# A recurrence stage whose transposed inputs all go ahead of the gates into the long buffer, half of them normalised by VectorE

### What does this kernel compute?

```python
x = x + 0.5 * _L0_ffn_ref(_layernorm(x), ...)
x = x + _L0_attn_ref(_layernorm(x), a_param, w_in, w_a)     # the recurrence
...
def _reference_tuple_inner(x, a_param, w_in, w_a):          # C = 8.0
    gate_x = jax.nn.sigmoid(block_diag_linear(x, w_in))
    gate_a = jax.nn.sigmoid(block_diag_linear(x, w_a))
    log_a = -C * jax.nn.softplus(a_param) * gate_a
    a = jnp.exp(log_a)
    multiplier = jnp.sqrt(1.0 - jnp.exp(2.0 * log_a))
    b = multiplier * (gate_x * x)
    y = linear_scan(a, b)                                   # y[t] = a[t] * y[t-1] + b[t], along 2048 tokens
```

### What was edited?

GpSimd now normalises only the odd chunks of the recurrence, with the same code as in the feed-forward layer, and VectorE the even ones (`normaliser`, four operations per chunk). VectorE copies each turned chunk to its place in `big_c` instead of to the ring `xt`; the gate matmuls read it there, and the gating works in place. TensorE turns chunks 5, 6 and 7 ahead of the gates of chunk 4, and VectorE's order of normalising, copying and gating for the first row is written out by hand; no copy stands in the loop of the recurrence any more.

```diff
@@ GpSimd: the recurrence keeps the odd chunks
             def normalise(s):
 
-                pool.wait_ge(sem("norm_ready", s), REP[s] + 1)
-                for i in range(0, CHUNKS // 2):
-                    for par in range(2):
-                        normalised(s, 2 * i + par, par)
-
-            def ffn(s):
-                C0, N0 = counted(s)
+                C0 = counted(s)[0]
                 pool.wait_ge(sem("norm_ready", s), REP[s] + 1)
                 for c in range(1, CHUNKS, 2):
                     pool.wait_ge(sem("xt_done", s), free(C0 + c))
...
+            def ffn(s):
+                C0, N0 = counted(s)
+                normalise(s)
@@ TensorE
+            def turned(s):
+
+                C0 = counted(s)[0]
+
+                def run(c, par):
+
+                    pe.wait_ge(sem(("xn_even", "xn_odd")[c % 2], s), C0 // 2 + c // 2 + 1)
+                    pe.wait_ge(sem("xt_copied", s), free(C0 + c))
+                    for t in range(CT):
+                        last = nc.tensor.transpose(bank(par)[:, t * P:(t + 1) * P], xn[:, par, t, :], ident[:, :])
+                    last.then_inc(sem("xt_done", s), 1)
+                return run
...
-                def gates(c, par, ahead):
-                    if ahead:
-                        ahead(c + 1, 1 - par)
-
+                def gates(c):
+
+                    tok = slice(CHUNK * c, CHUNK * (c + 1))
                     pe.wait_ge(sem("xt_copied", s), after(C0 + c))
                     pe.wait_ge(sem("tx_done", s), free(C0 + c))
-                    nc.tensor.matmul(bank(2 + par)[:, :], w_gx[:, :], xt[:, par, :], start=True, stop=True).then_inc(sem("gx_done", s), 1)
+                    nc.tensor.matmul(bank(2 + c % 2)[:, :], w_gx[:, :], big_c[:, tok], start=True, stop=True).then_inc(sem("gx_done", s), 1)
                     pe.wait_ge(sem("ta_done", s), free(C0 + c))
-                    nc.tensor.matmul(bank(4 + par)[:, :], w_ga[:, :], xt[:, par, :], start=True, stop=True).then_inc(sem("ga_done", s), 1)
+                    nc.tensor.matmul(bank(4 + c % 2)[:, :], w_ga[:, :], big_c[:, tok], start=True, stop=True).then_inc(sem("ga_done", s), 1)
...
-                ahead(0, 0)
-                for i in range(0, per_row // 2):
-                    for par in range(2):
-                        gates(2 * i + par, par, ahead)
-
-                gates(per_row, 0, ahead)
+                to_xt(0, 0)
+                for c in range(per_row):
+                    to_xt(c + 1, (c + 1) % 2)
+                    gates(c)
                 for c in range(per_row + 1, CHUNKS):
-                    gates(c, c % 2, ahead if c + 1 < CHUNKS else None)
+                    to_xt(c, c % 2)
+                gates(per_row)
+                for c in range(per_row + 1, CHUNKS):
+                    gates(c)
                     back(c - per_row - 1, (c - 1) % 2)
@@ VectorE
+            def normaliser(s):
...
+                def run(c):
+
+                    dve.wait_ge(sem("norm_ready", s), REP[s] + 1)
+                    dve.wait_ge(sem("xt_done", s), free(C0 + c))
+                    for t in range(CT):
+                        n = CT * c + t
+                        last = v.tensor_scalar(xn[:, 0, t, :], X[:, n, :], mean[:, n:n + 1], rstd[:, n:n + 1], ALU.subtract, ALU.mult)
+                    last.then_inc(sem("xn_even", s), 1)
+                return run
...
-                def copy(c, par):
+                def copy(c):
 
                     dve.wait_ge(sem("xt_done", s), after(C0 + c))
-                    dve.wait_ge(sem("ga_done", s), free(C0 + c))
-                    dve.wait_ge(sem("bx_done", s), free(C0 + c))
-                    v.tensor_copy(xt[:, par, :], bank(par)).then_inc(sem("xt_copied", s), 1)
-
-                def gated(c, par):
-
+                    v.tensor_copy(big_c[:, CHUNK * c:CHUNK * (c + 1)], bank(c % 2)).then_inc(sem("xt_copied", s), 1)
+
+                def gated(c):
+
+                    tok = slice(CHUNK * c, CHUNK * (c + 1))
                     dve.wait_ge(sem("tx_done", s), after(C0 + c))
-                    dve.wait_ge(sem("xt_copied", s), after(C0 + c))
-                    v.scalar_tensor_tensor(big_c[:, bass.ds(CHUNK * c, CHUNK)], tx_s[:, par, :], 1.0, xt[:, par, :],
-                                           ALU.add, ALU.mult).then_inc(sem("bx_done", s), 1)
+                    dve.wait_ge(sem("ga_done", s), after(C0 + c))
+                    v.scalar_tensor_tensor(big_c[:, tok], tx_s[:, c % 2, :], 1.0, big_c[:, tok], ALU.add, ALU.mult).then_inc(sem("bx_done", s), 1)
...
-                copy(0, 0)
-                for i in range(0, per_row // 2):
-                    for par in range(2):
-                        copy(2 * i + par + 1, 1 - par)
-                        gated(2 * i + par, par)
-
-
+                normal = normaliser(s)
+                normal(0)
+                normal(2)
+                copy(0)
+                copy(1)
+                normal(4)
+                copy(2)
+                normal(6)
+                copy(3)
+                copy(4)
+                gated(0)
+                copy(5)
+                copy(6)
+                gated(1)
+                copy(7)
+                gated(2)
+                gated(3)
                 for c in range(CHUNKS):
                     if c < per_row:
-                        if c + 1 < per_row:
-                            copy(per_row + c + 1, (c + 1) % 2)
-                        gated(per_row + c, c % 2)
+                        gated(per_row + c)
                     recur(c)
                     if c:
                         add(c - 1)
```

More of the change, by code:

```diff
@@ L585, in transposes @@
                 return run
-            def xn_transposes(s, count=CT):
-                return transposes(s, lambda par, t: xn[:, par, t, :], "xn_ready", "xt_done", "xt_copied", 0, P, count, D)
+            def turned(s):
[7 more added lines that the diff above has]
+                return run
             def ffn(s):
@@ L605, in project @@
                                      start=True, stop=True).then_inc(sem("u_done", s), 1)
[L607 to L613, removed]
+                to_xt = turned(s)
                 chunk_loop(CHUNKS // 2, to_xt, project)
@@ L697, in recurrence @@
                 pe.wait_ge(sem("bd_loaded"), 16 * 2 * LRU_HEADS)
-                def gates(c, par, ahead):
-                    if ahead:
-                        ahead(c + 1, 1 - par)
+                def gates(c):
+                    tok = slice(CHUNK * c, CHUNK * (c + 1))
                     pe.wait_ge(sem("xt_copied", s), after(C0 + c))
                     pe.wait_ge(sem("tx_done", s), free(C0 + c))
-                    nc.tensor.matmul(bank(2 + par)[:, :], w_gx[:, :], xt[:, par, :], start=True, stop=True).then_inc(sem("gx_done", s), 1)
+                    nc.tensor.matmul(bank(2 + c % 2)[:, :], w_gx[:, :], big_c[:, tok], start=True, stop=True).then_inc(sem("gx_done", s), 1)
                     pe.wait_ge(sem("ta_done", s), free(C0 + c))
-                    nc.tensor.matmul(bank(4 + par)[:, :], w_ga[:, :], xt[:, par, :], start=True, stop=True).then_inc(sem("ga_done", s), 1)
-                ahead = xn_transposes(s)
+                    nc.tensor.matmul(bank(4 + c % 2)[:, :], w_ga[:, :], big_c[:, tok], start=True, stop=True).then_inc(sem("ga_done", s), 1)
+                to_xt = turned(s)
                 back = transposes(s, lambda par, t: y_s[:, par, t * P:(t + 1) * P], "y_ready", "yt_done", "x_added", 6, P, CT, P)
                 per_row = T // CHUNK
-                ahead(0, 0)
-                for i in range(0, per_row // 2):
-                    for par in range(2):
-                        gates(2 * i + par, par, ahead)
-                gates(per_row, 0, ahead)
+                to_xt(0, 0)
+                for c in range(per_row):
+                    to_xt(c + 1, (c + 1) % 2)
+                    gates(c)
                 for c in range(per_row + 1, CHUNKS):
-                    gates(c, c % 2, ahead if c + 1 < CHUNKS else None)
+                    to_xt(c, c % 2)
+                gates(per_row)
+                for c in range(per_row + 1, CHUNKS):
+                    gates(c)
                     back(c - per_row - 1, (c - 1) % 2)
@@ L1379, in ffn @@
                 norm(s)
[L1381 to L1388, removed]
                 def sort(c):
```

### Where does the old version spend its time?

The page is one execution under the profiler, slowest core; times in us unless marked ns, Lnnn a source line. Parts: engine busy times, 40 slices in busy tenths (PEclk is TensorE's granted clock), DMA queues, the critical chain, the costliest instruction groups (busy, mean ns, idle before and its releaser), DMA issues.

```text
span 1169.4 us, 15705 instructions
## 1 busy us (share of the span) xinstructions
PE 975.0 (83%) x5186; PEld 763.3 (65%) x5186; DVE 803.8 (69%) x2283; ACT 493.0 (42%) x1067; POOL 381.0 (33%) x422
## 2 busy tenths in 40 slices
PE   2539764559699999899999967759999989999995
PEld 1427433337599999576676654449999957667664
DVE  4776677667688989664566248958988966456623
ACT  2437491447345555433323314424555543332330
POOL 1526631128566665100000026636666510000000
PEclk9878785769799999899999979979999999999997
DMA  6000000000000000000000000000000000000002
GB/s 222 1 0 1 1 0 1 1 0 1 1 1 2 1 1 1 1 1 1 2 1 1 1 1 1 1 1 1 1 2 1 1 1 1 1 1 1 1 1 72
DMA packets 6336, 9.58 MB, mean 8 GB/s; under 512 B 624, under 2 KB 4720, under 8 KB 6000
## 3 DMA queue, kind: packets, MB, share of 16 engines
q1 hardware_dynamic: 6256, 8.58, 2.3%
HBM read 6.48 MB, written 2.10 MB: 7 GB/s over the span
## 4 chain that ended last, share of the span: by engine, by line
PE 53%; issue 26%; DVE 14%; ACT 5%; POOL 1%; DMA 0%; DVEq 0%; ACTq 0%
PE PS L753 21%; PE PS L880 5%; PE PS L846 5%; PE PS L648 2%; PE PS L678 2%; PE PS L735 2%; PE PS L810 2%; DVE xn L1387 1%; PE PS L834 1%; PE PS L918 1%; PE PS L872 1%; PE PS L835 1%; PE PS L599 1%; DVE acc L1630 1%; PE PS L663 1%
## 5 line engine op out<-in xcount | busy, mean ns | idle before, releaser
L1157 ACT ACTIVATE prod<-PS,gate_s 128x192 f32<-128x192 f32 x384 | 140.4, 418 | 123.4 <-PE PS L753 119.0
L1630 DVE SCALAR_TENSOR_TENSOR acc<-PS,gate_s,acc 128x192 f32<-128x192 f32 x512 | 187.5, 404 | 6.7 <-PE PS L753 5.0
L753 PE MATMUL PS<-wqkv_h,xt_h 128*128 128x384 f32 x512 | 180.7, 353 | 2.8 <-ACT prod L1157 2.8
L753 PE MATMUL PS<-wqkv_h,xt_l 128*128 128x384 f32 x512 | 172.6, 337 | 0.0
L753 PE MATMUL PS<-wqkv_l,xt_h 128*128 128x384 f32 x512 | 172.4, 337 | 0.0
L1198 ACT ACTIVATE p_t<-PS 128x512 f32<-128x512 f32 (+3 forms) x160 | 84.1, 532 | 201.3 <-PE PS L837 121.3
L1699 DVE TENSOR_TENSOR mx_s<-PS,att_t 128x512 f32<-128x512 f32 x128 | 87.3, 687 | 96.3 <-PE PS L872 83.1
L880 PEld LDWEIGHTS PS<-late,mx_s 128*128 128x128 f32 x1024 | 135.1, 195 | 26.9 <-issue 20.8
L846 PE MATMUL PS<-p_t,qkv 128*65 128x512 f32 (+3 forms) x320 | 142.6, 531 | 0.0
L880 PE MATMUL PS<-late,mx_s 128*128 128x128 f32 x1024 | 139.1, 280 | 1.2 <-DVE X L1707 1.2
L1666 DVE TENSOR_REDUCE row_max<-PS 128x1 f32<-128x512 f32 (+3 forms) x160 | 94.3, 608 | 45.6 <-PE PS L810 32.0
(11 more groups left out here) (251 smaller groups left out, 1874.0 us busy)
## 6 DMA issues: line engine op xcount, KB each, us to landing
out_dram<-X SPq DMA_DIRECT2D x1, 2048.0 KB, 8.7
raw<-wqkv_dram SPq DMA_DIRECT2D x1, 1536.0 KB, 7.3
late<-late_dram SPq DMA_DIRECT2D x1, 1088.0 KB, 9.6
raw<-split_dram SPq DMA_DIRECT2D x1, 896.0 KB, 9.1
early<-early_dram SPq DMA_DIRECT2D x1, 745.5 KB, 4.1
w_gx<-w_in_dram SPq DMA_DIRECT2D x8, 1.0 KB, 4.0
w_ga<-w_a_dram SPq DMA_DIRECT2D x8, 1.0 KB, 2.1
X<-x_dram SPq DMA_DIRECT2D x2, 0.5 KB, 9.9
```

The lines of the kernel that those rows point to most:

```text
L753: last = nc.tensor.matmul(bank(4 + g % RING)[:, 0:2 * QKV], x_part[:, par, tok], w_part[:, cols], start=(m == 0), stop=(m == 2))
L1157: nc.scalar.activation(prod[:, t % 2, 2 * m + h, :], bank(4 + g % RING)[:, h * QKV:(h + 1) * QKV], ACT.Copy, scale=gate_s[:, par, t, e:e + ...
L1630: last = v.scalar_tensor_tensor(acc[:, q, h, :], y, weight, acc[:, q, h, :], ALU.mult, ALU.add)
```

### How long did it take before?

| | before |
|---|---|
| median of 3 runs | 1171.4 us |
| the profiled execution's own time | 1171.16 us |
| its span | 1169.4 us |
| TensorE matmul busy | 975.0 us (83%) |
| VectorE busy | 803.8 us (69%) |
| ScalarE busy | 493.0 us (42%) |
| GpSimd busy | 381.0 us (33%) |
| mean granted TensorE clock | 0.923 |
| the recurrence stage | from 134.6 us to 192.2 us |

### What happened to the run time?

Slower: a run takes 0.64% more time than it did.

The change made the kernel 0.64% slower: ratio 1.0064, 95% interval 1.0046 to 1.0082, or 7.5 us (5.4 to 9.6) on 1175 us. The medians are 1182.35 us with the change and 1175.08 us for the kernel before, measured together on one chip (9 runs each).

What follows compares the result with a forecast made beforehand. VectorE's unbroken last run, its start set by ScalarE finishing the first row, was taken to bound the recurrence stage. ScalarE's +5.5 us and the copies' -1.4 us gave +4.1 us: 1175.5 us forecast, range 1171.5 to 1178.5 us.

Steps and rivals of the forecast that it cites:

- ScalarE's wait for tanh buffers: Recurrence, first row: tanh of chunk 2 waits for VectorE's later gating of chunk 0, starting near 155.1 instead of 150.5 us.
- The start of the stage: Recurrence start: normalising chunks 0 and 2 plus a copy puts the first gate matmul near 142.6 instead of 141.8 us.
- the stretch from the tanh of chunk 2 to that of chunk 3: Recurrence, first row: from 155.1 to 158.5 us, as gating of chunk 1 waits for copies 5 and 6.
- +4.1 us: Recurrence stage: net lengthening, from ScalarE finishing the first row 5.5 us later and 1.4 us of copies removed.
- The copies taken out of the last run: VectorE's unbroken work ending the recurrence: copies of chunks 6 and 7 leave it, 0.68 us each, so -1.4 us.
- The way to be faster: Recurrence: TensorE warms sooner, chunk 4 is transposed some 4 us earlier, the delay vanishes; kernel about 1169.5 us.
- What was argued against: Recurrence: that faster normalisation helps; the prediction said it frees nothing that the end waits for.

### Why was the prediction right in its mechanism and wrong in its size?

**The main cause is ScalarE's wait for tanh buffers, and it was foreseen.** The change writes VectorE's order so that the gating of chunk 0 stands behind the copy of chunk 4 and that of chunk 1 behind the copy of chunk 6, while the tanh outputs lie in a ring of two. In the first trace ScalarE stood still 3.49 and 3.12 us until those gatings were done, finished the first row's gates 7.2 us later, and VectorE's last run, which sets the stage's end, began 7.2 us later. With the two gatings alone moved ahead, the recurrence stage fell from 63.65 to 59.79 us (before the change it took 57.59). With four tanh buffers instead of two and the order untouched it was 57.58 us, against 61.70 us for the changed kernel in the execution whose TensorE clock stayed up as well: 3.9 and 4.1 us by two routes. With the same operations on every engine, but the two gatings and the copy of chunk 3 ahead, the whole kernel measured 1.0018 of before (0.9995 to 1.0042) instead of 1.0064 (1.0046 to 1.0082): about 5 of the 7.5 us are a matter of VectorE's order.

**The start of the stage was sized well.** The first gate matmul was forecast 0.8 us later, behind the normalising of chunks 0 and 2 and a copy; it came 0.6 us later, counted from the stage's start (7.8 us instead of 7.2). VectorE's first four normalising operations took 2.79 us beside GpSimd and the next four 1.12; the forecast had allowed 2.8 and 1.4. The gating of chunk 1 took 1.54 us beside GpSimd, where it takes 0.68 us without it, and those 0.9 us were not in the sum. The Trainium skill, page "SBUF — State Buffer", section "SBUF: two separate sides", says that VectorE and GpSimd share one pair of ports under an exclusive lock. The traces agree: 2.79 against 1.12 us, and 1.54 against 0.68 us.

**The step that failed is the stretch from the tanh of chunk 2 to that of chunk 3, where the late copy of chunk 3 stops TensorE.** The prediction had the tanh of chunk 2 start 20.5 us after the stage's start and that of chunk 3 3.4 us later, at 23.9, with ScalarE done with the row at 26.5 us, 5.5 us later than before. It let the normalising of chunk 6 delay the copy of chunk 3, but only as time on VectorE's line, and put the effect on TensorE's clock at nothing; it named the clock only as a way to be faster. In the first trace the marks were 19.8, 25.5 and 28.2 us: the stretch took 5.75 us, and ScalarE was done 7.2 us later than before. The gate products of chunk 3 need the late copy, and TensorE idled 1.88 us for it. The gap by itself costs 0.8 to 1.1 us: with four tanh buffers and the gap the stage took 57.58 us, with gatings and copy all ahead and no gap 56.79, though the tanh of chunk 1 came 0.3 us earlier in the former. Behind the gap the granted clock was 0.56 over the next 3.4 us, and the two products took 1.69 and 1.91 us instead of about 1.0 each. In a second trace of the same kernel, with the same gap but products of 1.12 and 1.02 us, the stretch took 4.1 us, the row was done 4.8 us later than before and the stage took 61.70 us instead of 63.65. The fall of the clock behind the gap is 1.7 of these 2.0 us; the rest is the balance of 0.7 us gained before it, where the clock had risen earlier (from 11 to 12 us into the stage it was 1.00, against 0.50 in the first trace), and 0.4 us lost in the last run. The Trainium skill, page "TensorE: Matmul & The Clock Gate", Part 1, says that the gate goes by how busy the engine has lately been and that the number of cold matmuls (those at the lower clock) varies from run to run of one kernel. The two traces agree, with 0.56 behind the gap in one and full-speed products behind the same gap in the other.

**That +4.1 us was met in one trace is partly luck.** The stage of the second trace is 61.70 - 57.59 = 4.1 us longer than before, as forecast, but from +4.8 us until the end of the row and -0.7 us in the last run, where the sum had +5.5 and -1.4. The first trace has +7.2 and -1.1, together 6.1 us. Up to the tanh of chunk 2 the forecast was 0.7 us too late for the first trace and 1.4 us for the second, and from there to the end of the row 2.4 and 0.7 us too short.

**The copies taken out of the last run gave 1.1 and 0.7 us, not 1.4.** The run from the gating of chunk 4 to the end of the stage went from 30.8 to 29.7 us in the first trace and 30.1 in the second. In the second VectorE waited 0.34 us for a gate product in this run; the rest of the difference was not traced.

**A second term was missing: the neighbouring stage.** The forecast held all other stages equal. The feed-forward stage behind the recurrence, whose code is the same, took 112.06 and 111.95 us in two traces of before, 115.37 and 113.81 us in two of the changed kernel. From 10 to 20 us into it, the granted clock was 0.69 and 0.70 before, and 0.50 both times after. Recurrence and this stage together give 9.4 and 5.9 us more than the first trace of before, around the measured 7.5 (5.4 to 9.6). Whether the change causes the later rise of the clock is not settled. Of the variants, two with VectorE normalising had 0.50 there (115.29 and 117.51 us), the one with four tanh buffers, which normalises on VectorE too, had 0.93 and 110.35 us, and the one that normalised on GpSimd 0.72 and 111.43 us. So normalising on VectorE alone does not bring it; each of these is a single trace. The feed-forward stage ahead of the recurrence, which the change can't reach, varied between 115.3 and 120.2 us.

**The range was too narrow, and its base was low.** It spread the arithmetic of one stage, from one trace, over 7 us around a median of 1171.4 us from three runs. The kernel before itself ran from 1171.3 to 1177.4 us in nine runs, median 1175.1. Of the 6.9 us between the forecast 1175.5 and the measured 1182.35 us, 3.7 us are this base and 3.2 us the change. What lies beyond the 4.1 us foreseen is, as far as the traces show, up to 2.0 us of clock in the recurrence and 1.8 to 3.4 us in the feed-forward stage behind it, whose cause stays open.

**The way to be faster was not taken, and its figure was not its own sum.** The prediction gave 1169.5 us for the case that TensorE warms sooner, with only the copies saved and a little lost at the start. From 1171.4 us these terms give 1170.0 us or a little more. That case needed the transposes of chunk 4 some 4 us earlier; counted from the stage's start they began 0.3 us later than before in the first trace and 0.4 us earlier in the second.

**What was argued against came out so.** More normalising capacity gave nothing to the end: with gatings and copy moved ahead and VectorE still normalising, the stage took 56.79 us, 0.8 us less than before. ScalarE was done with the row 0.3 us later and the last run was 1.1 us shorter. The whole kernel measured 1.0018 of before (0.9995 to 1.0042), so no gain shows. Nor does the normalising work as such cost the time. With all of it back on GpSimd and the gatings still late, ScalarE waited 1.80 and 0.93 us for them and the stage took 59.52 us, 1.9 us longer than before; with the even chunks on VectorE and gatings and copy early, neither ScalarE nor TensorE waited there. In the order as changed it does add its part, by where it stands.

### What carries over to other kernels?

When an order of work is written out by hand on one engine, check each operation that gives a buffer back against the engine that waits for it: here a gating of 0.68 us, put behind two copies and a normalising step, held ScalarE for 3.5 us through a ring of two, while VectorE itself was idle 2.59 us because that normalising step needed the half of `xn` that TensorE had still to read. A short operation that frees or feeds another engine goes ahead of work that is only needed later. And price a new idle gap on TensorE twice, once for the gap and once for a clock that may fall behind it: here about 1 us for the gap, and 1.7 us more in one of two traces of the same kernel.

### What did the runs show of the hardware that was not expected?

An idle gap of 1.88 us on TensorE, always the same, was followed in two traces (the changed kernel, and the one with only the gatings ahead) by products of 1.7 to 1.9 us, and in two (the changed kernel again, and the one with four tanh buffers) by products of 1.0 to 1.1 us. Of the kernel with only the gatings ahead, the windows say:

```profile
152.00:154.40 2.40, 0.54 (x5) 0.30 (x3) 1.75 (x6) 2.37 (x5) 0.67 (x1) 1.00 0.00 0
154.40:157.80 3.40, 3.38 (x5) 1.30 (x6) 1.16 (x2) 0.96 (x2) 0.00 (x0) 0.55 0.00 0
```

The fall comes while TensorE is already busy again: the clock is 1.00 in the mostly idle 2.4 us and 0.55 in the busy 3.4 us behind them. From 11 to 12 us into the stage, some 7 us before the gap's end, the granted clock was 0.50 and 0.53 in the two traces where it later fell, and 1.00 in the two where it stayed up: the clock's earlier course differed too, and whether that decides is not shown. With gatings and copy all ahead it was 0.52 there, and without a gap the clock did not fall.

The gap is not needed for a fall. With all normalising on GpSimd TensorE had no idle gap longer than 1.46 us before the gates of chunk 4, and yet the clock fell there: it was 1.00 up to 159 us of that trace and 0.50 from 160 to 162.5 us, and the two products took 1.92 and 1.78 us. One trace doesn't tell whether a gap is dear.
